# Routing moved out of its own stage and into the attention stage

**Profile.** How to read it: one execution, slowest core, us unless ns; L and a number is a source line. 1 busy time by engine, 2 the same in 40 slices (tenths; PEclk the granted TensorE clock), 3 DMA queues, 4 the chain that set the end, 5 groups by cost and what they waited for, 6 DMA issues and landing times. The chain is left out here.

```text
span 653.5 us, 12079 instructions
## 1 busy us (share of the span) xinstructions
PE 529.8 (81%) x3190; PEld 348.7 (53%) x3191; DVE 318.1 (49%) x898; ACT 280.9 (43%) x665; POOL 274.8 (42%) x332
## 2 busy tenths in 40 slices
PE   3846899999999999595039993399999999999950
PEld 1424456565666665332027772277777777776730
DVE  2327678887788986205813331033333333333288
ACT  3652667677676666243013331033333333333310
POOL 5653245654543443400267777223333343333500
PEclk9877899999999999799559997599999999999985
DMA  7498868565645500280034442223333333332398
GB/s 245 132 228 229 244 183 219 160 173 138 171 128 130 129 10 4 104 241 11 24 137 154 157 141 105 81 89 98 97 104 105 97 100 101 105 97 88 107 393 305
DMA packets 51846, 90.89 MB, mean 139 GB/s; under 512 B 11889, under 2 KB 41841, under 8 KB 49841
## 3 DMA queue, kind: packets, MB, share of 16 engines
q1 hardware_dynamic: 42813, 63.34, 33.9%
q0 software_dynamic: 8992, 27.05, 11.5%
HBM read 54.40 MB, written 32.28 MB: 133 GB/s over the span
## 5 line engine op out<-in xcount | busy, mean ns | idle before, releaser
L1351 PE MATMUL f_up_ps<-w_up,f_x_t 128*128 (+1 forms) x412 | 144.2, 473 | 0.5 <-ACT f_x_t L1380 0.5
L1290 POOL DMA_INDIRECT token_y<-f_y,f_y_rows x71 | 68.1, 959 | 130.6 <-DVE f_y L1420 127.4
L1404 DVE TENSOR_TENSOR f_act<-f_up_ps,f_gated 128x176 f32<-128x176 f32 x103 | 35.2, 342 | 146.0 <-ACT f_gated L1387 146.0
L780 DVE TENSOR_REDUCE row_max<-score_ps 128x8 f32<-128x512 f32 x128 | 84.5, 682 | 5.8 <-PE score_ps L477 5.1
L1351 PEld LDWEIGHTS f_up_ps<-w_up,f_x_t 128*128 128x128 f32 x412 | 71.3, 193 | 25.4 <-issue 1.7
L659 ACT ACTIVATE probs<-shift_ps 128x512 f32<-128x512 f32 x128 | 72.9, 595 | 25.6 <-PE shift_ps L497 25.5
L1394 ACT ACTIVATE f_act_t<-f_at_ps 88x256 f32<-88x256 f32 x103 | 39.1, 379 | 80.9 <-PE f_at_ps L1361 80.9
L1314 PE MATMUL f_xt_ps<-ident,f_x_in 128*128 128x128 f32 x190 | 37.3, 279 | 41.8 <-DMA f_x_in<-xn_all 21.7
L1387 ACT ACTIVATE f_gated<-f_up_ps 128x176 f32<-128x176 f32 x103 | 32.7, 317 | 87.8 <-PE f_up_ps L1351 87.8
L1368 PE MATMUL f_y_ps<-w_down,f_act_t 88*128 (+1 forms) x206 | 63.8, 391 | 3.1 <-issue 1.6
L1314 PEld LDWEIGHTS f_xt_ps<-ident,f_x_in 128*128 128x128 f32 x190 | 27.1, 144 | 67.8 <-DMA f_x_in<-xn_all 22.1
(11 more groups left out here) (152 smaller groups left out, 830.3 us busy)
## 6 DMA issues: line engine op xcount, KB each, us to landing
q_op<-q_dram SPq DMA_DIRECT2D x48, 256.0 KB
f_x_in<-sorted_x SPq DMA_DIRECT2D x71, 128.5 KB, 2.0
f_chosen<-token_y POOLq DMA_DIRECT2D x8, 1024.0 KB, 14.1
q_dram<-q_parts SPq DMA_DIRECT2D x24, 256.0 KB, 4.0
k_op<-k_dram SPq DMA_DIRECT2D x48, 128.0 KB
x_sb<-in_x SPq DMA_DIRECT2D x8, 512.0 KB, 7.4
xn_all<-in_ctx_t SPq DMA_DIRECT2D x8, 512.0 KB, 5.4
out<-x_sb SPq DMA_DIRECT2D x16, 256.0 KB, 6.0
```

What stands on the lines that cost most here:

```text
L780: nc.vector.reduce_max(row_max[:, p % 2, 8 * u:8 * u + 8], score_ps[u % 2][:].rearrange("p (n t) -> p n t", t=SEQ), AX.X).then_inc(max_rea ...
L1290: nc.gpsimd.indirect_dma_start(io.token_y, bass.IndirectOffsetOnAxis(ap=y_rows[k % WAYS][:], axis=0), y_sb[k % WAYS][:], None).then_inc(y_ ...
L1351: last = nc.tensor.matmul(up_ps[b][:], x_t[b][:, h], w_up[:, h, e, :], start=(h == 0), stop=(h == HALVES - 1))
```

**Old kernel.**

- time, median of 3: 655.59 us (653.16 to 655.59)
- the profiled execution: 655.31 us, span 653.5 us
- TensorE busy: 529.8 us (81%)
- VectorE busy: 318.1 us (49%)
- ScalarE busy: 280.9 us (43%)
- GpSimd busy: 274.8 us (42%)
- mean granted TensorE clock: 0.913

**Reference program.**

```python
x = x + _L0_xattn_ref(_layernorm(x), ctx_2048, ctx_2048, Wq, Wk, Wv, Wfc, bfc)
h = _layernorm(x)                                    # 4096 tokens x 256
scores = softmax(h @ gate_w.T)                       # 8 experts
topk_w, topk_idx = lax.top_k(scores, 2)
topk_w = topk_w / (topk_w.sum(-1, keepdims=True) + 1e-20)
# for each expert e: y_e = (silu(h @ w1g_e) * (h @ w1u_e)) @ w2_e, inner width 176
# moe = sum over the two chosen experts of weight * y_e
shared = (silu(h @ sw1.T) * (h @ sw2.T)) @ sw3.T
x = x + moe + shared
```

**Modification.** The routing stage is gone. Each expert gets a fixed region of 33 tiles in the sorted array, so that a token's row depends only on the tokens before it. Tiles are routed in four groups of eight: for the first three groups the gate is computed in attention slots 20 to 31, two tiles a slot, the choices and rows a few slots later, and from slot 29 GpSimd scatters three tiles a slot. The last eight tiles are taken as the first shared items, with the gate's eight columns beside the shared up weights, and routed in items 8 to 17. Blank rows go in by plain transfers behind each expert's last row. Shared items before the sorted ones are 20 (24 before), after them 12 (8 before); they read `xn_all` directly. The experts' weights are loaded at the start of the last stage. The buffers of the query parts hold the shared weights later, and `k_rest` shares the buffer of `v_t`.

```diff
-ROW = EMBED + 1
+ROW = EMBED + 2
 WAYS = 4
-FIRST_PART = 6
-SORT_TILES = TILES // 2
-EARLY = 8
-SHARED_FIRST = 24
-BLANK_TILES = MAX_TILES - TILES * TOP_K
+SHARED_FIRST = 20
+
+REGION_TILES = TILES + 1
+REGIONS_END = EXPERTS * REGION_TILES
+SPARE_TILES = MAX_TILES - TILES * TOP_K
+BLANK_SETS = EXPERTS + SPARE_TILES
+
+GROUP_TILES = 8
+SORT_GROUPS = TILES // GROUP_TILES
+GROUP_PAIRS = GROUP_TILES // 2
+GATED_PAIRS = GROUP_PAIRS * (SORT_GROUPS - 1)
+GATE_SLOT = CHUNK_TILES * (CHUNKS - LEAD)
+LOGIT_SLOTS = [GATE_SLOT + GROUP_PAIRS * (g + 1) for g in range(SORT_GROUPS - 1)]
+RANK_SLOTS = [LOGIT_SLOTS[0] + 4, LOGIT_SLOTS[1] + 4, LOGIT_SLOTS[2] + 3]
+SCATTER_SLOT, SCATTERS = RANK_SLOTS[0] + 1, 3
+SCATTER_TURNS = [(g, n, g * GROUP_TILES + t) for g in range(SORT_GROUPS) for n in range(TOP_K) for t in range(GROUP_TILES)]
+SCATTERED = SCATTERS * (TILES + 5 - SCATTER_SLOT)
...
+    def choose(self, dve, g, n, less_eight):
+
+        keep, nc, p, w = self.keep, self.nc, self.keep.scores, self.keep.work
+        tiles = slice(g * GROUP_TILES, (g + 1) * GROUP_TILES)
+        self.then(dve, nc.vector.tensor_tensor(w[:], p[:], self.by_tile(keep.top[:, n, tiles]), ALU.is_equal))
+        self.then(dve, nc.vector.scalar_tensor_tensor(w[:], w[:], -float(EXPERTS), self.all_tiles(keep.iotas[:, 0]),
+                                                      ALU.mult, ALU.add))
+        self.then(dve, nc.vector.tensor_reduce(less_eight, w[:], AX.X, ALU.min))
+        self.then(dve, nc.vector.tensor_tensor(keep.hot[:, n], self.all_tiles(keep.iotas[:, 1]),
+                                               self.by_tile(less_eight), ALU.is_equal))
...
+    def rank(self, pe, g, ps):
+
+        keep, nc = self.keep, self.nc
+        pe.wait_ge(keep.mask_ready, g + 1)
+        if g == 0:
+            pe.wait_ge(keep.ones_set, 1)
+        out = ps.rearrange("p (t e) -> p t e", e=EXPERTS)
+        nc.tensor.matmul(out, keep.before[:], keep.mask[:], start=True, stop=False)
+        for far in range(1, GROUP_TILES):
+            nc.tensor.matmul(out[:, far:], keep.ones[:], keep.mask[:, 0:GROUP_TILES - far], start=False, stop=False)
+        if g >= 1:
+            nc.tensor.matmul(out, keep.ones[:], self.all_tiles(keep.sums[:, g]), start=False, stop=False)
+        return nc.tensor.matmul(out, keep.ones[:], self.all_tiles(keep.region[:]), start=False, stop=True)
...
+    def scatter(self, pool, turns):
+
+        keep = self.keep
+        for g, n, t in turns:
+            pool.wait_ge(keep.row_ready, g + 1)
+            self.nc.gpsimd.indirect_dma_start(
+                keep.sorted_x, bass.IndirectOffsetOnAxis(ap=keep.row[:, n, t:t + 1], axis=0),
+                keep.xn_all[:, t, :], None).then_inc(keep.sorted_in, 16)
...
-        q_parts = sb("q_parts", [P, 2, 3, 2 * CHUNK_TILES, HALVES, SEQ], BF16)
+        q_parts = keep.w_shared[:].bitcast(BF16).rearrange("p (b t s h q) -> p b t s h q", b=2, t=3, h=HALVES, q=SEQ)
         q_rest = sb("q_rest", [P, HALVES, CHUNK], F32)
         k_parts = sb("k_parts", [KV, 2, 3, 2 * CHUNK + P], BF16)
-        k_rest = sb("k_rest", [KV, CHUNK], F32)
         v_t = sb("v_t", [P, CHUNK], F32)
+        k_rest = v_t[0:KV]
...
+                    sp.dma_start(io.sorted_x[REGIONS_END * P:, :], io.blank[EXPERTS * P:, :]).then_inc(keep.spare_in, 16)
+                if k == GATE_SLOT + 8:
+                    for b in range(2):
+                        sp.wait_ge(q_stored[b], STORED * (CHUNKS // 2))
+                    sp.dma_start(keep.w_shared[:, 0:keep.shared_width], io.w_shared).then_inc(keep.shared_in, 16)
+            sp.wait_ge(keep.shared_in, 16)
...
+                if k == SCATTER_SLOT - 1:
+                    pool.wait_ge(keep.prefetched, 16 * len(keep.prefetch))
+                    nc.gpsimd.tensor_copy(xn_all[:, :, EMBED], keep.token_rows[:]).then_inc(keep.tokens_set, 1)
+                if k >= SCATTER_SLOT:
+                    if k == SCATTER_SLOT:
+                        pool.wait_ge(keep.tokens_set, 1)
+                    done = SCATTERS * (k - SCATTER_SLOT)
+                    sorter.scatter(pool, SCATTER_TURNS[done:done + SCATTERS])
...
+            def gate_transposes(j):
+                pe.wait_ge(xn_ready, 2 * j + 2)
+                if j == 0:
+                    pe.wait_ge(k_rest_ready, CHUNKS)
+                    pe.wait_ge(v_ready, CHUNKS)
+                else:
+                    pe.wait_ge(logits_ready, j)
+                for g, rank_slot in enumerate(RANK_SLOTS):
+                    if rank_slot == GATE_SLOT + j:
+                        pe.wait_ge(keep.placed, g + 1)
+                for i in range(2):
+                    for h in range(HALVES):
+                        last = nc.tensor.transpose(project_ps[:, (HALVES * i + h) * P:(HALVES * i + h + 1) * P],
+                                                   xn_all[:, 2 * j + i, h * P:(h + 1) * P], ident[:])
+                last.then_inc(gate_xt_done, 1)
...
+                pe.wait_ge(gate_xt_ready, j + 1)
+                for i in range(2):
+                    for h in range(HALVES):
+                        last = nc.tensor.matmul(logits_ps[:, i], gate_xt[:, i, h], keep.gate[:, h],
+                                                start=(h == 0), stop=(h == HALVES - 1))
+                last.then_inc(logits_done, 1)
...
+                if k in RANK_SLOTS:
+                    sorter.place(dve, RANK_SLOTS.index(k), rank_ps)
                 if d_on:
                     take_moments(k - 4)
                     take_mean(k - 4)
+                if k == GATE_SLOT:
+                    dve.wait_ge(keep.prefetched, 16 * len(keep.prefetch))
+                for g, logit_slot in enumerate(LOGIT_SLOTS):
+                    if k == logit_slot:
+                        dve.wait_ge(logits_ready, GROUP_PAIRS * (g + 1))
+                        sorter.shift(dve, g)
+                    if k == logit_slot + 1:
+                        sorter.softmax(dve, g)
+                    if k == logit_slot + 2:
+                        sorter.first_choice(dve, g)
+                    if k == RANK_SLOTS[g] - 1:
+                        sorter.second_choice(dve, g)
...
-            for t in range(EARLY):
-                nc.gpsimd.indirect_dma_start(
-                    io.sorted_x, bass.IndirectOffsetOnAxis(ap=keep.row[:, 0, t:t + 1], axis=0),
-                    xn_all[:, t, :], None).then_inc(keep.sorted_in[t // SORT_TILES], 16)
...
-        COMBINE_LAG = 3
+        COMBINE_LAG = 4
         EXPERT_END = SHARED_FIRST + MAX_TILES
-
-
-
-        def tile_of(k, r):
-
-            return (k if k < SHARED_FIRST else k - MAX_TILES) + WAYS * r
+        RANK_ITEM = GROUP_TILES + 5
+        ORDER = [*range(TILES - GROUP_TILES, TILES), *range(TILES - GROUP_TILES)]
+        last_group = SORT_GROUPS - 1
+        sorter = Sorter(nc, keep)
+
+        def tile_of(k):
+
+            return ORDER[k if k < SHARED_FIRST else k - MAX_TILES]
...
+            sp.dma_start(w_up[:], io.w_up).then_inc(experts_in, 16)
+            sp.dma_start(w_down[:], io.w_down).then_inc(experts_in, 16)
+            sp.wait_ge(tails_ready, 1)
+            for e in range(EXPERTS):
+                row = sp.value_load(tail_row[0:1, e:e + 1], min_val=0, max_val=(REGIONS_END - 1) * P)
+                sp.dma_start(io.sorted_x[bass.ds(row, P), :], io.blank[e * P:(e + 1) * P, :]).then_inc(tails_in, 16)
+
             def load(k, r):
                 way = k % WAYS
-                if k >= EXPERT_END:
+                if not is_sorted(k):
                     return
-                if k >= WAYS:
-                    if is_sorted(k - WAYS):
-                        sp.wait_ge(rows_read, k - SHARED_FIRST + WAYS * r - WAYS + 1)
-                    else:
-                        sp.wait_ge(xt_done, k + WAYS * r - WAYS + 1)
-                if is_sorted(k):
-                    if k == SHARED_FIRST:
-                        for half in sorted_in:
-                            sp.wait_ge(half, 16 * TOP_K * SORT_TILES)
-                        sp.wait_ge(keep.blank_in, 16 * BLANK_TILES)
-                    sp.dma_start(x_in[way][:], io.sorted_x[bass.ds((k - SHARED_FIRST + WAYS * r) * P, P), :]
-                                 ).then_inc(x_loaded[way], 16)
-                else:
-                    sp.dma_start(x_in[way][:, 0:EMBED].unsqueeze(1), xn_all[:, bass.ds(tile_of(k, r), 1), 0:EMBED]
-                                 ).then_inc(x_loaded[way], 16)
-            pipeline(sp, [load])
+                if k == SHARED_FIRST:
+                    sp.wait_ge(sources_ready, 1)
+                    sp.wait_ge(tails_in, 16 * EXPERTS)
+                    sp.wait_ge(keep.spare_in, 16)
+                    sp.wait_ge(keep.sorted_in, 16 * TOP_K * TILES)
+                if k >= SHARED_FIRST + WAYS:
+                    sp.wait_ge(rows_read, k - SHARED_FIRST - WAYS + 1)
+                row = sp.value_load(source[0:1, k - SHARED_FIRST:k - SHARED_FIRST + 1], min_val=0,
```

(204 more changed lines are left out.)

480 lines of the change are left out of this document (173 added, 307 removed).

**Effect.** Faster: a run takes 8.1% less time than it did.

| | before | after |
|---|---|---|
| time, median | 655.59 us (653.16 to 656.11, 4 runs) | 601.85 us (601.03 to 603.97, 4 runs) |
| ratio, 95% interval | 1 | 0.9192 (0.9159 to 0.9225) |
| span of the profiled execution | 653.5 us | 599.1 us |
| TensorE busy | 529.8 us (81%) | 513.5 us (86%) |
| VectorE busy | 318.1 us (49%) | 324.4 us (54%) |

The kernel is 53.7 us faster. TensorE's busy time fell by only 16.3 us; the rest is idle time that is gone.

What follows compares the result with a forecast made beforehand. The prediction took TensorE to bound attention and the expert items, with two waits between. Sorted items 66 us earlier, less 6 us for four more shared items behind them, gave net 60 us off 655.6 us: 596 us, range 580 to 613 us.

Steps and rivals of the forecast that it cites:

- Removing the stage frees 64.5 us: Routing stage between attention and the expert items: removing it takes away 272.5 to 337 us, 64.5 us.
- attention pays 16 us for it: Attention: the price of the added gate, ranks, vector chains and scatters, put at 16 us.
- 12 us for the gate on TensorE: Attention's twelve gate slots: added transposes and narrow matmuls cost TensorE an estimated 1 us a slot.
- 2 us for ranks: Attention: the ranks added there cost 2 us.
- 3 us for chains and scatters in the last slots: Last slots of attention: VectorE's chains and the scatters cost 3 us.
- The slower end that was named, 670 us: Attention's last sixteen slots: small vector steps stretch each by over 5 us, scatters delay normalisation; 670 us, chance of slower 0.03.
- So the last stage starts at about 289 us.: End of attention: with routing removed and attention's price paid, the last stage starts at about 289 us.
- the last eight tiles' rows at 327 us: Last stage: the last group's rows come near 327 us, its 16 scatters end at 346 us.
- The forecast's pace of the queue, 1.15 us: GpSimd's queue: 1.15 us a scatter, from 13 in 15 us, so 24 in the queue end at 317 us.
- Twenty shared items at 2.5 us, with 7 us lost to routing on VectorE: Start of the last stage: 20 shared items at about 2.5 us, plus 7 us for routing steps, end at 346 us.
- The sorted tiles keep their pace: Last stage: sorted items begin at about 352 us instead of 418 us and keep their pace.
- Four more shared items at the end cost 6 us: After the sorted items: four more shared items take 10 us of TensorE, about 4 us come back from fewer additions.

**Why the prediction was right, and which steps were off.**

**The main cause.** The sorted items wait for GpSimd's queue of scatters, and the change starts that queue 71.5 us earlier: its first scatter is issued at 250.1 us, in the middle of attention, in place of 321.6 us, after a routing stage whose vector steps left TensorE idle for some 30 us. The last one is issued 59.5 us earlier, at 354.0 us in place of 413.5 us, and the sorted items begin at 359.6 us in place of 418.4 us. With all scatters held back until the last stage, but routing still done inside attention, the kernel took 618.6 us: so of the 53.7 us some 37 us come with the removed stage and the other parts of the change, and 16.7 us come from the 24 scatters issued before the last stage. In that kernel too TensorE waited for the queue, for 32.4 us: it started at 290.7 us, 30.9 us earlier than in the kernel before, and held seven scatters fewer, because blank rows are now plain transfers (7 of 1.26 us, an estimate of 8.9 us); its last scatter was issued at 370.9 us, 42.6 us earlier. No run took the earlier start and the shorter queue apart. With nine scatters early the time was 606.7 us. These nine gave 1.3 us each, which is the queue's own pace, 0.96 us and a gap of 0.30 us; the other fifteen gave 4.9 us together. The queue is by now only just the bound: with four more shared items ahead of the sorted ones TensorE did not wait for it at all, and the time was the same, 601.5 us.

**Removing the stage frees 64.5 us, and attention pays 16 us for it.** The 16 us were 12 us for the gate on TensorE, 2 us for ranks and 3 us for chains and scatters in the last slots, which add up to 17 us. The first two, 14 us, were nearly right with 15.9 us: TensorE's last multiplication by the output weights ends at 282.2 us in place of 268.7 us, 13.6 us later, and the last ranks bring it to 284.6 us, 2.3 us more. That TensorE's work is paid for in these slots is shown by doubling the gate's transposes: 6.5 us more of them made the kernel 5.4 us slower. The slower end that was named, 670 us, was small vector steps that stretch every slot, together with scatters that hold up GpSimd's normalisation. VectorE, 88% busy there before, did not stretch the slots that far; the hold-up came, but it showed only at the end of attention.

**"So the last stage starts at about 289 us."** This is the step that missed: it started at 299.7 us. The term at fault is the 3 us for the chains and scatters of the last slots, which measured 11.3 us: 15.1 us from TensorE's last matmul to the next stage, less the 3.8 us that stood there before as well. That it is the scatters is shown by the kernel with only nine of them in attention, none before the last five normalisations: there it is 4.8 us from TensorE's last matmul to the next stage. In those slots the matmuls thin out, but GpSimd still has three scatters of 1.26 us and 2.1 us of normalisation each, in order. It ran on until 296.9 us, 12.3 us after TensorE's last matmul, and then 2.8 us passed before the last stage's first GpSimd instruction. The Trainium skill, page "GPSIMD Engine Reference", section 4 (When to use GPSIMD), says that a DMA issued through this engine has its descriptors generated by a pair of its cores; the trace agrees in that a scatter takes 0.96 us of GpSimd's own time (0.98 us on average, 64 of them).

**Why that miss of 10.7 us cost only about 6 us.** The forecast had the last eight tiles' rows at 327 us, their scatters done at 346 us and the sorted items at 352 us; measured were 335.1, 355.0 and 359.6 us, 7.6 to 9 us late. The forecast's pace of the queue, 1.15 us, was read from 13 scatters in 15 us, of which the first had begun before that window and the last ran past it. Measured are 1.26 us, so the last 16 took 19.9 us in place of 19 us. The hold-up at the end of attention was not lost time for the queue: the scatters that caused it would have stood in it anyway. With only nine scatters in attention the last stage started 10.8 us earlier and the kernel was 4.9 us slower. The queue had just one gap left in the last stage, 4.7 us before 335.1 us, waiting for the last eight tiles' rows.

**Twenty shared items at 2.5 us, with 7 us lost to routing on VectorE.** They took 54 us in place of 57 us: twenty items from 299.7 us to about 353.8 us, 4 us over 2.5 us each. So the term for routing was too large: of the 4 us, 2 us lie in three items that were held up to 3.6, 3.1 and 2.9 us from one item's transposes to the next, and 1.1 us in the first item, which took 3.6 us at a granted clock of 0.66 from 299.6 to 305 us. In the first two of the three TensorE waited for VectorE's `f_act`, 0.86 and 0.43 us.

**The sorted tiles keep their pace.** Right: 181.2 us from the first to the last load of a sorted tile in both kernels.

**Four more shared items at the end cost 6 us: 10 us of TensorE, less 4 us of additions that come back.** Right in mechanism and nearly in size. From the last load to the closing run of additions it is 44.7 us in place of 35.4 us, 9.4 us more, and that run is 30 additions in 12.0 us in place of 42 in 16.7 us, 4.7 us less; the whole is 4.5 us longer. With four of these items moved back to the front, 9.9 us of TensorE's work went and 6.3 us of additions came, 3.5 us less in all. The other 1.0 us of the 4.5 us stands with eight items behind as before. The change also begins the additions one item later behind the shared items; whether that is the 1.0 us no run tested. Between the first addition and the last shared result (566.0 to 583.4 us) VectorE is busy for 16.1 us and TensorE for 14.1 of 17.4 us, so VectorE is all but full there.

Together the sum came to 596 us and 601.85 us were measured, inside the range of 580 to 613 us. That it came so near is in part luck, as misses both ways offset each other. The last stage started 10.7 us late; the shared items gave back 2.9 us, the wait behind them 0.3 us and the tail 1.5 us, which leaves 6.0 us.

**What to carry to other kernels.**

Follow the in-order engine that feeds the next stage, not only the busiest one: a queue of fixed-cost issues (here 64 of 1.26 us) is a bound of its own, and its end follows from when it starts, how many stand in it and its gaps. Starting it while another stage still runs is worth its pace for every entry moved (1.3 us each for the first nine here), as long as the entries do not delay that stage's own end; once they do, much of this is lost (0.3 us each for the next fifteen). Work put into slots where the bounding engine is full is paid for nearly in full (5.4 of 6.5 us here), so a stage moved there gains mainly the idle time that it had.

**What the runs showed of the hardware.**

The 0.96 us that a scatter shows on GpSimd do not tell when its data have landed. In the change the last one is issued at 354.03 us, its record ends 0.96 us later, and it lands 2.66 us after the issue (2.74 us with all scatters late). The Trainium skill, page "Perfetto Trace Analysis", section "DMA Instruction — SWDGE (GPSIMD)", says that the record ends when the descriptors are written and not when the data have moved; the trace agrees. The Trainium skill, page "DMA: Bandwidth & Descriptors", section "Anatomy of one DMA — SWDGE (gpsimd) path", gives about 2.0 us plus the bytes at 436 GB/s, an estimate of 2.3 us for the 132 KB of one scatter; 2.66 us were measured. The queue's pace, 1.26 us, is less than half of this, so one scatter is issued before the one ahead has landed, and only the last one's landing is waited for.

Scatters issued in the middle of attention did not slow TensorE there by an amount that can be seen: its last multiplications by the output weights start at 281.1 us with them, at 280.7 us with nine and at 282.4 us with none.
